# Matmuls of a zeroed tile in TensorE's idle places, ahead of the first gate and up product of a cross-attention and FP4 feed-forward kernel

### What does this kernel compute?

```python
def fp4_quant_dequant(x):                       # blocks of 16 along the last dim
    xb = x.reshape(shape[:-1] + (shape[-1] // BLOCK, BLOCK))
    scale = jnp.maximum(jnp.max(jnp.abs(xb), axis=-1, keepdims=True) / 6.0, 1e-12)
    q = _GRID[jnp.searchsorted(_MID, jnp.abs(xb / scale))] * jnp.sign(xb / scale) * scale
    return q.reshape(shape)
def fp4_linear(x, w):
    return jnp.einsum('bsk,nk->bsn', fp4_quant_dequant(x), fp4_quant_dequant(w))
def xattn(hidden, ctx):
    probs = jax.nn.softmax(jnp.einsum('bld,bvd->blv', hidden, ctx), axis=-1)
    return jnp.einsum('blv,bvd->bld', probs, ctx)
def ffn(x, w_gate, w_up, w_down):
    h = jax.nn.silu(fp4_linear(x, w_gate)) * fp4_linear(x, w_up)
    return fp4_linear(h, w_down)
x = x + xattn(layernorm(x), ctx)
x = x + ffn(layernorm(x), w_gate, w_up, w_down)
```

### Which lines change?

A zeroed FP16 tile of 128 x 512 is added, set by the first instruction of DVE. `fill_idle(count)` waits for it once and has PE run `count` matmuls of it, 512 columns each, into `down_ps`; nothing reads what they write. It stands in ten places of PE's list, 47 matmuls in all. Nothing else is changed.

```diff
--- before.py
+++ after.py
@@ -90,6 +90,7 @@
         minus_mean = sb("minus_mean", [P, P])
         minus_half = sb("minus_half", [P, PAIR])
 
+        idle_load = sb("idle_load", [P, BANK], F16)
         ones_row = sb("ones_row", [1, P])
         gate_row = sb("gate_row", [1, P])
         up_row = sb("up_row", [1, P])
@@ -166,6 +167,7 @@
         w_rest_loaded = sem("w_rest_loaded")
         rows_stored = sem("rows_stored")
         ident_step, ident_ready, ident16_ready = sem("ident_step"), sem("ident_ready"), sem("ident16_ready")
+        idle_load_ready = sem("idle_load_ready")
         center_ready, half_ready, rows_of_ones_ready = sem("center_ready"), sem("half_ready"), sem("rows_of_ones_ready")
         def per_pair(name):
             return [sem(f"{name}{q}") for q in range(PAIRS)]
@@ -995,6 +997,7 @@
                 dve.scalar_tensor_tensor(rows, down_view(n), h_out[:, n:n + 1], rows, ALU.mult,
                                          ALU.add).then_inc(rows_ready[n], 1)
 
+            dve.memset(idle_load[:], 0.0).then_inc(idle_load_ready, 1)
             w_block_max(0)
             w_block_max_of_rest()
             w_block_scale(0)
@@ -1221,6 +1224,11 @@
         def _(pe):
             PRODUCTS = ((0, 0), (0, 1), (1, 0))
 
+            def fill_idle(count):
+                pe.wait_ge(idle_load_ready, 1)
+                for _ in range(count):
+                    pe.matmul(down_ps[:], idle_load[:, 0:P], idle_load[:], start=True, stop=True)
+
             def center_ctx():
                 pe.wait_ge(ctxT_loaded, 16)
                 pe.wait_ge(center_ready, 1)
@@ -1369,23 +1377,33 @@
                             pe.matmul(down_view(n), hT[n % 2][0:rows, ch, :], wd[0:rows, HC + ch, :], start=False, stop=False)
                 last.then_inc(down_ready, 1)
 
+            fill_idle(10)
             center_ctx()
+            fill_idle(8)
             score(0)
+            fill_idle(7)
             transpose_tops(0)
             transpose_probs(0)
             spread_exponents(0)
             score(1)
             mix(0)
+            fill_idle(8)
             transpose_probs(1)
             transpose_gu(0)
+            fill_idle(2)
             mix(1)
+            fill_idle(2)
             score(2)
+            fill_idle(2)
             transpose_gu(1)
             transpose_tops(1)
             transpose_probs(2)
+            fill_idle(2)
             transpose_gu(2)
             mix(2)
+            fill_idle(3)
             score(3)
+            fill_idle(3)
             transpose_gu(3)
             transpose_gu(4)
             spread_exponents(1)
```

### Where does the old version spend its time?

One profiled execution on the slowest core, in us unless ns is written; L12 is line 12 of the kernel. 1 busy time (PEld: TensorE's weight loads), 2 busy tenths in 40 slices (PEclk: granted clock), 3 DMA queues, 4 the chain that ended last, 5 costly groups with the idle time before them and its releaser, 6 DMA issues.

```text
span 108.2 us, 1809 instructions; the slowest of 8 cores (106.1 to 108.2 us)
## 1 busy us (share of the span) xinstructions
PE 85.2 (79%) x552; PEld 56.1 (52%) x552; DVE 90.4 (84%) x229; ACT 67.1 (62%) x143; POOL 42.8 (40%) x69
## 2 busy tenths in 40 slices
PE   0054469639989979979797969799999997799980
PEld 0053349326867953434545444448656477576650
DVE  0435699999999999559999999999999999798901
ACT  4007499579899889345779756967266172754230
POOL 6053249647870510640360493930165705710000
PEclk9999999999999999999999999999999999999999
DMA  3799995000000000000000000000000200020211
GB/s 84 176 304 294 281 330 202 0 0 3 3 0 0 0 6 0 0 0 0 0 0 0 6 3 3 0 0 6 0 0 0 97 0 0 6 97 0 97 48 48
DMA packets 2968, 5.67 MB, mean 52 GB/s; under 512 B 336, under 2 KB 720, under 8 KB 2960
## 3 DMA queue, kind: packets, MB, share of 16 engines
q1 hardware_dynamic: 2960, 5.57, 16.6%
HBM read 4.52 MB, written 1.05 MB: 51 GB/s over the span
## 4 chain that ended last, share of the span: by engine, by line
PE 63%; DVE 14%; ACT 8%; issue 6%; DMA 5%; SPq 1%; DVEq 0%; ACTq 0%
PE gu_ps L1343 23%; PE down_ps L1366 10%; PE down_ps L1369 6%; PE mag_ps L1260 6%; PE mag_ps L1241 5%; DMA ctxT<-ctxT_dram 5%; PE hT_ps L1295 4%; PE hT_ps L1354 3%; DVE h L919 3%; PE gu_ps L1229 2%; ACT hT L597 2%; ACT silu L581 2%; DVE x L995 1%; PE mag_ps L1251 1%; PE down_ps L1324 1%
## 5 line engine op out<-in xcount | busy, mean ns | idle before, releaser
L1343 PE MATMUL gu_ps<-wgu,zT 128*128 128x512 f16 (+1 forms) x144 | 32.5, 381 | 3.7 <-DVE h L919 2.8
L1343 PEld LDWEIGHTS gu_ps<-wgu,zT 128*128 128x128 f16 x144 | 14.0, 101 | 19.7 <-issue 5.1
L406 POOL TENSOR_TENSOR h<-h,h_inv 128x704 f32<-128x704 f32 x7 | 11.0, 1565 | 20.4 <-DVE h_inv L933 20.4
L1366 PE MATMUL down_ps<-wd,hT 128*128 128x256 f16 x88 | 16.7, 274 | 1.2 <-DVE x L995 0.8
L597 ACT ACTIVATE hT<-hT_ps 128x640 f16<-128x640 f16 (+1 forms) x16 | 11.5, 754 | 6.4 <-PE hT_ps L1354 6.1
L581 ACT ACTIVATE silu<-gu_ps,gu_exp 128x256 f32<-128x256 f32 (+1 forms) x16 | 8.6, 554 | 10.1 <-PE gu_ps L1343 10.0
L393 POOL TENSOR_TENSOR w_v<-w_v,w_inv 128x1024 f32<-128x1024 f32 (+2 forms) x5 | 9.9, 1980 | 6.7 <-DVE w_inv L764 6.7
L1369 PE MATMUL down_ps<-wd,hT 128*128 128x256 f16 (+1 forms) x48 | 11.4, 274 | 0.0
L741 DVE TENSOR_REDUCE w_scale<-w_v 128x32 f32<-128x512 f32 (+3 forms) x6 | 5.5, 913 | 6.8 <-DMA w_v<-w_gu_dram 6.8
L387 POOL TENSOR_TENSOR ln_rstd<-ln_vareps,minus_half 128x2 f32<-128x2 f32 x8 | 5.9, 740 | 11.2 <-DVE ln_vareps L729 11.2
L1366 PEld LDWEIGHTS down_ps<-wd,hT 128*128 128x128 f16 x88 | 7.9, 98 | 3.7 <-DVE x L995 1.8
(11 more groups left out here) (117 smaller groups left out, 175.2 us busy)
## 6 DMA issues: line engine op xcount, KB each, us to landing
x_in<-x_dram SPq DMA_DIRECT2D x4, 256.0 KB, 9.2
xT_in<-xT_dram SPq DMA_DIRECT2D x4, 256.0 KB, 9.6
out_dram<-x SPq DMA_DIRECT2D x3, 256.0 KB, 2.2
w_v<-w_dn_dram SPq DMA_DIRECT2D x2, 352.0 KB, 9.2
w_v<-w_gu_dram SPq DMA_DIRECT2D x2, 256.0 KB, 3.3
w_v<-w_gu_dram SPq DMA_DIRECT2D x1, 512.0 KB, 6.6
w_v<-w_gu_dram SPq DMA_DIRECT2D x1, 384.0 KB, 7.9
out_dram<-x SPq DMA_DIRECT2D x2, 128.0 KB, 1.9
```

The source lines that it names most:

```text
L406: pool.tensor_tensor(v, v, over_h_blocks(h_inv[:, n]), ALU.mult).then_inc(h_v_ready[n], 1)
L1343: last = pe.matmul(gu_ps[:, a * P:b * P], zT[q][:, t, zh, c, :], wgu[:, wh, c, a * P:b * P], start=(i == 0), stop=(i == len(steps) - 1))
L1366: last = pe.matmul(down_view(n), hT[n % 2][:, ch, :], wd[:, ch, :], start=(ch == 0), stop=(ch == HC - 1))
```

### How long did it take before?

| | |
|---|---|
| time, median of 3 runs | 110.97 us (110.74 to 111.38) |
| profiled execution: span of the slowest core | 108.2 us |
| spans of the 8 cores | 106.1 to 108.2 us |
| PE busy | 85.2 us (79%), 552 matmuls |
| DVE busy | 90.4 us (84%) |
| ACT busy | 67.1 us (62%) |
| granted PE clock, every core | 1.000 |

### Faster or slower?

The edit saved 1.3% of the run time.

The changed kernel takes 109.02 us (median of 4 runs, 108.91 to 109.5) against 110.85 us before: 1.83 us less, ratio 0.9865, 95% interval 0.9817 to 0.9913. The profiled execution took 109.0 us, its slowest core 106.9 us. Six of its cores span 105.1 to 105.8 us; before, no core was under 106.1 us.

A forecast was written before the change was run, and what follows sets the result against it. Up to the first gate and up product, VectorE and TensorE were taken to work almost without a gap. Ending VectorE's wait there gave 110.97 - 1.9 = 109.1 us, range 107.9 to 111.6.

The forecast's parts named there:

- The sum: First gate and up product: twelve matmuls 2.0 us shorter, gain capped near VectorE's 1.85 us wait; 110.97 - 1.9 = 109.1 us.
- PE comes to the fast level only after some 4 us of wide products without a gap: Before the change, TensorE was slow up to the first gate and up product, fast after some 4 us of it.
- The 393 ns: Per 512-column matmul in the first twelve gate and up products (4.72 us); also each fill's cost if the level drops.
- The extra 0.34 us at the exponent product: VectorE's wait for the exponent product, added to the near 1.85 us at which the gain was capped.
- The first 33 fills lie mostly in waits, and the 14 in the full stretch are paid for by faster mixes and scores: First 33 mostly in waits, such as 2.62 us; 14 cost 3.2 us, repaid by mixes and scores, about 0.9 us each.
- The way to the other side: Bursts between small FP32 products lose the fast level; 14 fills cost 5.5 us, about 113 us; slower by over 0.5%: 0.17.

### Why was the prediction right, and where its steps fell short?

**The main cause.** The 47 added matmuls of zeros (the fills) raised TensorE (PE) from its slow clock level, 1.2 GHz, to the fast one, 2.4 GHz, ahead of the first gate and up product; that shortened the product, and VectorE had waited for it. With fills of 512 columns the kernel took 109.02 us instead of 110.85 us, and the product's first twelve matmuls 2.76 us on seven of eight cores, where four cores had needed 4.57 to 5.11 us; with the same 47 instructions at 8 columns it was 0.5% slower than before and the twelve took 4.3 to 5.3 us on six cores. Leaving out half of those twelve matmuls, with no fill at all, gave a ratio of 0.9874, beside 0.9865 for the full change.

**The sum: 2.0 us off the product, capped by a wait of 1.85 us, total 1.9 us; measured 1.83 us.** The direction, the path and the size hold, but that the number came within 0.1 us is partly luck. It was drawn from one core, core 4 of the kernel before, as if all were like it. Four of eight cores had the product at 2.76 us already, with no wait behind it. Since the slowest core sets the time, the slow four counted. Between the profiled executions the single cores went from a gain of 3.0 us (core 0) to a loss of 1.4 us (core 7) up to the first h; the longest of the eight went from 31.9 to 31.0 us, counted from VectorE's first write of `w_v` out of PSUM to the first h, the product of silu and up in the first tile. The spans of these two executions differ by 1.3 us (108.2 and 106.9 us), because that of the kernel before was a good one: in 24 other runs its slowest core spanned 108.7 to 109.7 us, median 108.95 us, and in the four of the changed kernel 106.8 to 107.3 us. So the 1.83 us are what a core with the slow product gains, less what an unlucky core of the changed kernel loses. The slowest core of each of these four executions had a mean granted clock of 0.92 to 0.936, as core 7 has in the profile, which suggests that it was of the same kind; only the one was profiled.

**PE comes to the fast level only after some 4 us of wide products without a gap.** This holds on the core it was read from and on the three others with a slow product. Cores 2, 3, 5 and 7 were at the fast level when the product began, after nothing but small products and transposes. The 393 ns taken as the price of a matmul at the slow level is a mean over both levels: on core 0, where all twelve ran slowly, it was 426 ns.

**The extra 0.34 us at the exponent product.** This is VectorE's wait for a small product ahead of the large one. It was gone on the cores that kept the fast level: on core 0 it was worth 0.43 us, and 0.18 us came at a score's maximum (VectorE's first use of an attention score), which the prediction had not named. With fills absent and the product halved, the 0.34 us stayed. So the faster small work ahead of the product has a worth of its own: cores that had the fast product before the change needed 29.6 to 29.9 us to the first h, and six cores after it 28.8 to 29.3 us.

**The first 33 fills lie mostly in waits, and the 14 in the full stretch are paid for by faster mixes and scores.** True where the level is up: a mix took 1.13 us instead of 2.07 us, a score 1.00 us instead of 1.97 us. It fails on a core whose level falls just ahead of the 14. Core 7 did that after an idle of 3.01 us, waited 1.77 us for PE, and at 106.9 us became the slowest core while most stood near 105.2 us. The prediction treated a level brought up early and kept there as one condition for the kernel; it is met or missed core by core.

**The way to the other side: bursts of two and three do not hold the level, about 113 us.** The waits came where the bursts met a slow level, and the price was too high. With the last 14 fills alone the bursts began at the slow level on every core and VectorE waited 1.6 to 1.8 us for PE; the fills raised the level between 32 and 35 us, so the later ones cost half and the first product was fast on all eight cores. For the slowest core wait and gain about cancelled: it spanned 109.05 us against 108.95 us before. The kernel was 0.66% slower than before, not by 2 us, and nearly all of that lies outside the cores' spans, where its cause stays open. With the first 33 alone the level fell in an idle gap of 2.17 us and the time was that of before (ratio 0.9982). The bursts did hold the level, then, when it was up on arrival.

**A busy engine at the slow level.** Before the change PE of core 4 was busy 4.00 of 4 us in 32 to 36 us, with small FP32 products and 128-column transposes, and a mix (probabilities times context) in it took 2.07 us, against 1.13 us at 46 us. The row gives start and end, length, PE's busy time, then that of its weight loads, DVE, ACT and POOL, and the granted clock, DMA share and GB/s:

```profile
32.00:36.00 4.00, 4.00 (x15) 2.97 (x14) 3.99 (x15) 4.00 (x8) 0.69 (x1) 1.00 0.00 0
```

In the changed kernel ten fills in a row, 4.45 us on core 0, came ahead of the fast level, at which seven fills took 1.67 us at 12 us. The Trainium skill, "TensorE: Matmul & The Clock Gate", section "The HAM clock gate (the "warmup" mystery)", says that the slow level is the default, that activity releases it, and that what watches the activity does not start anew with the kernel. The trace agrees on the last point: cores 0 and 3 before the change did the same work, and one had the fast level by the first product and the other some 5 us later. If activity is taken as the busy time of the profile, the 4 us above do not agree.

### What carries over to other kernels?

Before a kernel's time is explained by TensorE work, compare equal instructions early and late (2.07 us against 1.13 us for one mix) on every core, not on one: the granted clock read 1.00 for both. Filling idle places pays where a slow product ends another engine's wait; the fills have to raise the level ahead of the full stretch, and also close the new gaps that the faster work opens, as either half alone gave nothing (ratio 0.9982 for the first 33 fills, 1.0066 for the last 14). The time is set by the unluckiest core, so look at the spread of the cores as well as at the median, and look at several executions: the one profile of the kernel before was 0.75 us better than its median.

### What did the runs show of the hardware?

- The granted clock of the profile before read 1.00 from the start, through some 40 us in which matmuls ran at half speed (426 ns for 512 columns at the end of them, on core 0). In the changed kernel it agreed with the durations only from its first fall on.
- Matmuls of zeros raise the level: in the changed kernel ten of 512 columns took 4.45 us on core 0, and at 12 us seven took 1.67 us. With 8 columns each they did not.
- Where the level changes differs between cores of one execution. Before the change the first product took between 2.76 and 5.11 us on eight cores with the same program.
- With the first 33 fills alone the level fell about a gap of little over 2 us (2.17 us idle on core 2, granted clock 0.70 in 28 to 32 us, then a mix at 2.07 us again). It also fell without such a gap: on core 0 of the changed kernel near 17 us, after 4 us in which PE was busy 2.24 us with no idle place above 0.68 us. With the last 14 alone it fell on one core even behind the first gate and up product (18 matmuls in 5.41 us instead of 3.73 us).
- The time of a kernel can grow outside the spans of its cores: with the last 14 fills alone it lay 2.05 to 3.07 us above the slowest core's span, with the kernel before 1.74 to 2.15 us. No run shows the cause.
